# Order of the early loads of an adaLN/RWKV kernel on eight cores, and one and a half dummy matmuls fewer

## The chip, the cores and the metric

The kernel runs on the eight cores of one Trainium2 chip, each with its own share of the batch and no exchange between cores. The metric is the device time of the slowest core, in microseconds (us). Cores 0 to 3 are one die, cores 4 to 7 the other. Before the change the median of three runs is 46.0 us (45.7 to 46.08).

## The reference, cut to what matters

The input x is 16 x 256 x 128 (batch, length, features); each batch element is modulated by its own row of `L0_c`:

```python
mod = (silu(c) @ wmod).reshape(16, 6, 1, 128)
sa, ca, ga, sb, cb, gb = six parts of mod            # ga, gb: magnitude at least 0.25
h = layernorm(x) * (1 + ca) + sa
x = x + ga * rwkv_block(h)      # layernorm, time mix, k/v/r, wkv recurrence, @ att_wo, layernorm, channel mix
h = layernorm(x) * (1 + cb) + sb
x = x + gb * channel_mix(h)     # W_r, W_k, W_v with their own mixes mu_r, mu_k
```

The first thing computed is therefore the mean and variance of x and, beside it, the shift `sa` and the scale `ca`; they need x, the vector c and the first two of the six 128-column parts of `wmod`.

## The kernel before, in words

Each core has two batch elements (b = 0, 1). Features are the 128 partitions, the 256 time steps are columns, so an activation of one element is a 128 x 256 float32 tile. A matmul of TensorE shows in the trace as two weight loads and two passes. The order of the work on each engine is written out by hand: the lists of calls at the end of each block (`@block.tensor`, `@block.scalar`, `@block.vector`, `@block.gpsimd`, `@block.sync`) are the order in which the instructions are issued, and each engine executes its list in order; semaphores tie the engines together.

The early part, which the change touches, goes like this:

- **Loads.** SyncE (SP) issues `first_s` (x of element 0, 13 parameter vectors and c, 135.5 KB; semaphore x0), then `X1` (x of element 1, 128 KB; x1), then `mat[0]` (att_wk, att_wv, att_wr, 192 KB; mat0). Then it waits until `first_s` has landed and issues the later four modulation parts (`mod_rest`, 256 KB) and `mat[1]`, `mat[2]` (448 KB each). The first two modulation parts (128 KB, semaphore mod_in1) are issued by ScalarE, on its own queue, as the first thing in its block (line 513), ahead of its table load (line 514).
- **TensorE.** It begins with six 128 x 128 dummy matmuls of constants (lines 344 and 345) and one dummy of 64 columns (`warm(64)`, lines 196 to 198 and 346), into a bank that is overwritten later. Then come `centre1(0)` (x of element 0 minus its mean; line 206, waits for x0), `mod_scale` (line 211, waits for mod_in1 and for csilu), `centre1(1)` (line 206, waits for x1), `v1(0)` (variance, line 230), `mod_shift` (line 214), `v1(1)`, `yc(0)` (line 237), and so on; `vr_bias` (lines 242 and 243) is the first to need mat0, and `v2` (line 230, into bank_D) follows it.
- **c's branch.** When `first_s` lands, ScalarE takes exp(-c) (`ce`), VectorE makes silu(c) in three small steps (`csilu`, lines 553 to 560), `mod_scale` multiplies it with the modulation weights, and VectorE adds 1 (`scale1`, line 564). With scale1 and the squares of ScalarE (`sq1`) VectorE makes `XM` (line 583).
- **Onward.** From XM follow Z (line 588), H1 (line 610), and the first projection `k(0)`: the first matmul of line 201, into bank_B. GpSimd prepares the projections' weights (`fold`, lines 529 and 531) once mat0 has landed.

After k(0) come the wkv scans, the second layer norm, the channel mixes and the output: `x4(b, i)` writes X4 (line 758), and SP stores each element's 128 KB when its second half is ready (lines 187 to 190).

Of the kernel before, what the change touches and what calls it, by code (L numbers as in the profile page):

```python
# [5 lines left out]
F32 = mybir.dt.float32  # L6
# [4 lines left out]
B, L, D = 16, 256, 128  # L11
# [31 lines left out]
def build(nc, first, x1, mats, wmod, out):  # L43
    ctx = ExitStack()
    with ctx:
        def sb(name, *shape):
            return ctx.enter_context(nc.sbuf_tensor(name, [D, *shape], F32))

        def sems(prefix, names):
            return {n: ctx.enter_context(nc.semaphore(f"{prefix}_{n}")) for n in names.split()}  # L50

        mat = [sb(f"mat{n}", sum(WIDTH[w] for w in part)) for n, part in enumerate(WEIGHTS)]
        wmod_s = sb("wmod_s", 6 * D)
# [26 lines left out]
        def padded(name):  # L80
# [13 lines left out]
        bank = [{n: ctx.enter_context(nc.psum_tensor(f"bank_{n}{b}", [D, 2, L], F32)) for n in "ABCD"}  # L94
                for b in range(NB)]
# [68 lines left out]
        def upto(b, i):  # L164
            return b * PARTS + i + 1

        s = sems("s", "x0 x1 mat0 mat1 mat2 mod_in1 mod_rest store")
        t = sems("t", "mod_scale mod_shift modc vr_bias wo_c later xc v1 y v2 k v r den x2c x2 v3 kf0 kf1 rf f x3c v4 r2 k2 f2")
        a = sems("a", "ce decay sq1 ln1 rn1 sq2 ln2 rn2 zg vr_bias wo_c m2 m1 b2 a2 xe rc er lr rs ld rd sq3 ln3 rn3 tr"
                      " kr0 kr1 ks3 fc ef lf rf sq4 ln4 rn4 kr4 e2 l2 r2")  # L170
# [7 lines left out]
        @block.sync  # L178
        def _(sp):
            sp.dma_start(first_s[:, :], first).then_inc(s["x0"], 16)  # L180
            sp.dma_start(X1[:, :], x1).then_inc(s["x1"], 16)
            sp.dma_start(mat[0][:, :], mats[:, 0:AT[1]]).then_inc(s["mat0"], 16)
            sp.wait_ge(s["x0"], 16)
            sp.dma_start(wmod_s[:, 2 * D:], wmod[:, 2 * D:]).then_inc(s["mod_rest"], 16)
            sp.dma_start(mat[1][:, :], mats[:, AT[1]:AT[2]]).then_inc(s["mat1"], 16)
            sp.dma_start(mat[2][:, :], mats[:, AT[2]:AT[3]]).then_inc(s["mat2"], 16)
            for b in range(NB):
                sp.wait_ge(d["x4"], upto(b, PARTS - 1))
                sp.dma_start(out[:, b], X4[:, b]).then_inc(s["store"], 16)
            sp.wait_ge(s["store"], 16 * NB)  # L190

        @block.tensor
        def _(pe):
            mm = nc.tensor.matmul

            def warm(columns):
                mm(bank[1]["C"][:, :, :].rearrange("p a b -> p (a b)")[:, 0:columns], one,
                   nc.const_aps.tensor(1.0, (D, columns), F32), start=True, stop=True)

            def mixed(out_t, weight, h_now, h_before):  # L200
                mm(out_t, w_now[weight][:, :], h_now, start=True, stop=False)  # L201
# [139 lines left out]
                mm(f2_psum(b, i), w("W_v"), part_of(KS4, b, i), start=True, stop=True).then_inc(t["f2"], 1)  # L341

            one = nc.const_aps.tensor(1.0, (D, D), F32)
            for _ in range(6):
                mm(bank[1]["C"][:, 0, 0:D], one, one, start=True, stop=True)  # L345
            warm(64)
            pe.wait_ge(g["center"], 1)
            centre1(0), mod_scale(), centre1(1), v1(0), mod_shift(), v1(1), yc(0), mod_shift_centred(), yc(1)
            vr_bias(), v2(0), v2(1), mod2(), k(0), r(0), k(1), centre_wo(), val(0), r(1), den_bonus(0), val(1), den(0)
# [8 lines left out]
        def _(act):  # L358
# [151 lines left out]
                act.wait_ge(a["l2"], upto(b, i))  # L510
                ac(part_of(R2, b, i), part_of(L2, b, i), ACT.Exp, scale=-1.0).then_inc(a["r2"], 1)

            act.dma_start(wmod_s[:, 0:2 * D], wmod[:, 0:2 * D]).then_inc(s["mod_in1"], 16)
            act.preload_act_table_set(ACT_LN_EXP)  # L514
            ce_(), exp_decay(), sq1(0), sq1(1), ln1(0), rn1(0), ln1(1), rn1(1), sq2(0), sq2(1), zg(0), ln2(0), rn2(0)
            zg(1), ln2(1), vr_bias_columns(), rn2(1), rc(0), er(0), m2(0), xe(0), b2(0), m1(0), copy_wo(), a2(0)
# [309 lines left out]
```

## Time and profile before

The page and, unless a core is named, the rows are of core 2, the slowest by its span.

| what | value |
|---|---|
| the profiled execution's own time | 45.98 us |
| span of core 2, first to last instruction | 44.2 us |
| spans of the eight cores | 42.2 to 44.2 us |
| busy: TensorE passes (PE) | 37.6 us, 85% |
| busy: VectorE (DVE) | 32.0 us, 72% |
| busy: ScalarE (ACT) | 30.1 us, 68% |
| busy: GpSimd (POOL) | 4.8 us, 11% |
| share of the chain that ended last | PE 66%, ACT 14%, DVE 7% |

The page follows the slowest core. The time of the execution is 1.8 us more than that span, which is what lies around the first and last instruction. Busy shares are means over the whole span; for a change at the start the early part has to be read by itself, from the chain and the timeline.

### The profile page before, as it was taken

The page shows a single profiled execution, that of the slowest core. Times are in us where ns is not written, and L with a number is a line of the kernel's source. Part 1 is how long each engine was busy: PE and PEld are TensorE (multiplying, and loading weights), DVE is VectorE, ACT ScalarE, POOL GpSimd, SP SyncE. Part 2 cuts the span into 40 slices and gives each one's busy share as a digit, 9 for nine tenths or more (in the row PEclk, how much of TensorE's full clock was granted, in tenths as well). Part 3 has the DMA queues.
Part 4 walks back from the last instruction along what each step waited for, and adds up shares of the span by engine and source line. Part 5 has one row for each costly group of instructions (what it writes and reads, how often), then busy time and mean ns, then how long its engine had stood idle before and what let it go on. Part 6 is the DMA issues. An engine that isn't in the chain of part 4 may idle for free.

```text
span 44.2 us, 767 instructions; the slowest of 8 cores (42.2 to 44.2 us)
## 1 busy us (share of the span) xinstructions
PE 37.6 (85%) x210; PEld 32.0 (73%) x210; DVE 32.0 (72%) x112; ACT 30.1 (68%) x91; POOL 4.8 (11%) x17
## 2 busy tenths in 40 slices
PE   2999999898999999999789999999999999950000
PEld 3998789597888888635658879999989999720000
DVE  2205895949989999997797987958577899894000
ACT  0922488999079999999437799969757799960000
POOL 3500069200940000000000000000000000000000
PEclk9999999999999999999999999999999999999955
DMA  0497979960000000000000000000000000031300
GB/s 0 34 291 212 69 196 314 240 224 29 0 7 0 0 0 0 7 0 0 0 0 0 0 0 15 0 0 0 0 0 0 0 0 0 0 119 15 111 5 3
DMA packets 1300, 2.09 MB, mean 47 GB/s; under 512 B 144, under 2 KB 912, under 8 KB 1296
## 3 DMA queue, kind: packets, MB, share of 16 engines
q1 hardware_dynamic: 1152, 1.91, 16.9%
q10 hardware_dynamic: 144, 0.13, 0.9%
q8 instruction: 2, 0.03, 0.4%
q14 instruction: 2, 0.02, 0.1%
HBM read 1.78 MB, written 0.26 MB: 46 GB/s over the span
## 4 chain that ended last, share of the span: by engine, by line
PE 66%; ACT 14%; DVE 7%; issue 2%; DVEq 0%
PE bank_C L345 7%; PE bank_D L302 4%; PE bank_A L317 4%; PE bank_C L317 4%; PE bank_B L302 4%; PE bank_B L230 4%; PE bank_B L201 3%; PE bank_D L292 3%; PE bank_A L206 3%; PE bank_B L202 2%; PE bank_B L287 2%; PE bank_C L237 2%; PE bank_C L307 2%; PE bank_C L201 2%; PE bank_B L283 2%
## 5 line engine op out<-in xcount | busy, mean ns | idle before, releaser
L360 ACT ACTIVATE RN<-LV 128x256 f32<-128x256 f32 (+1 forms) x10 | 3.7, 373 | 0.2
L345 PE MATMUL bank_C<-const-float32-1.0 128*128 128x128 f32 x12 | 2.9, 432 | 0.8 <-PEq L820 0.8
L345 PEld LDWEIGHTS bank_C<-const-float32-1.0 128*128 128x128 f32 x12 | 2.6, 330 | 0.7 <-issue 0.7
L317 PE MATMUL bank_C<-KS,mat 128*128 128x128 f32 x16 | 3.1, 275 | 0.0
L317 PE MATMUL bank_A<-KS,mat 128*128 128x128 f32 x16 | 3.1, 275 | 0.0
L360 ACT ACTIVATE LV<-bank_B 128x256 f32<-128x256 f32 (+1 forms) x6 | 2.1, 342 | 1.4 <-PE bank_B L230 0.8
L230 PE MATMUL bank_B<-SQ,mean_of 128*128 128x256 f32 x8 | 2.7, 423 | 0.1
L718 DVE TENSOR_TENSOR KS<-KR 128x256 f32<-128x256 f32 x6 | 2.4, 420 | 0.5 <-ACT KR L360 0.5
L317 PEld LDWEIGHTS bank_A<-KS,mat 128*128 128x128 f32 x16 | 2.6, 192 | 0.1
L317 PEld LDWEIGHTS bank_C<-KS,mat 128*128 128x128 f32 x16 | 2.5, 192 | 0.1
L302 PE MATMUL bank_D<-MK,mat 128*128 128x256 f32 x8 | 2.1, 390 | 0.0
L514 ACT ACT_TABLE_LOAD x1 | 1.3, 1283 | 1.2 <-PEq L820 1.2
L302 PE MATMUL bank_B<-MK,mat 128*128 128x256 f32 x8 | 2.1, 379 | 0.0
L360 ACT ACTIVATE KR<-bank_D 128x512 f32<-128x512 f32 (+1 forms) x4 | 1.7, 432 | 0.5 <-PE bank_D L302 0.5
L230 PEld LDWEIGHTS bank_B<-SQ,mean_of 128*128 128x128 f32 x8 | 1.2, 188 | 1.2 <-ACT SQ L360 1.2
L360 ACT ACTIVATE RC<-bank_A,r_bias 128x256 f32<-128x256 f32 x2 | 0.9, 471 | 1.3 <-PE bank_A L202 1.3
L553 DVE TENSOR_SCALAR ce<-ce 128x2 f32<-128x2 f32 x1 | 0.2, 170 | 2.3 <-ACT ce L360 2.3
L302 PEld LDWEIGHTS bank_D<-MK,mat 128*128 128x128 f32 x8 | 1.4, 189 | 0.4 <-DVE MK L702 0.2
L292 PE MATMUL bank_D<-G,wo_c 128*128 128x256 f32 x4 | 1.4, 431 | 0.3 <-DVE G L683 0.3
L360 ACT ACTIVATE SQ<-bank_A 128x256 f32<-128x256 f32 x2 | 0.8, 384 | 1.3 <-PE bank_A L206 1.3
L738 DVE TENSOR_SCALAR H<-N,scale,shift 128x128 f32<-128x128 f32 x4 | 1.4, 346 | 0.3
L360 ACT ACTIVATE M<-ZETA 128x256 f32<-128x256 f32 x4 | 1.6, 403 | 0.0
(188 smaller groups left out, 119.7 us busy)
## 6 DMA issues: line engine op xcount, KB each, us to landing
mat<-mats SPq DMA_DIRECT2D x2, 448.0 KB, 6.3
wmod_s<-wmod SPq DMA_DIRECT2D x1, 256.0 KB, 4.1
out<-X SPq DMA_DIRECT2D x2, 128.0 KB, 2.6
mat<-mats SPq DMA_DIRECT2D x1, 192.0 KB, 4.1
first_s<-first SPq DMA_DIRECT2D x1, 135.5 KB, 2.7
wmod_s<-wmod ACTq DMA_DIRECT2D x1, 128.0 KB, 2.9
X<-x SPq DMA_DIRECT2D x1, 128.0 KB, 2.9
```

What stands on the lines that cost most here:

```text
L201: mm(out_t, w_now[weight][:, :], h_now, start=True, stop=False)
L202: return mm(out_t, w_before[weight][:, :], h_before, start=False, stop=True)
L206: mm(xc(b), center[:, :], x_in(b), start=True, stop=True).then_inc(t["xc"], 1)
L230: mm(into(b), mean_of[:, :], SQ[n][:, b, :], start=True, stop=True).then_inc(t[count], 1)
L292: mm(x2c(b), wo_c[:, :], G[:, b, :], start=False, stop=True).then_inc(t["x2c"], 1)
L302: ins = mm(hidden(b, pair)[:, i, :], w("ffn_wk", 2 * pair + i), MK[:, b, :], start=True, stop=True)
L317: ins = mm(f_psum(b, i), w("ffn_wv", j), KS[:, b, j, i * T:(i + 1) * T], start=j == 0, stop=j == KT - 1)
L345: mm(bank[1]["C"][:, 0, 0:D], one, one, start=True, stop=True)
L360: return nc.scalar.activation(out_t, source, func, **kw)
L514: act.preload_act_table_set(ACT_LN_EXP)
L718: ve.tensor_tensor(KS[:, b, j, :], KR[:, b, j, :], KR[:, b, j, :], ALU.mult).then_inc(d[f"ks{j}"], 1)
L738: ve.tensor_scalar(now_part(H4, b, i), part_of(N4, b, i), scale2[:, b:b + 1], shift2[:, b:b + 1], ALU.mult, ALU.add).then_inc(d["h4"], 1)
```

## The change

SP now issues the first two modulation parts itself, between `first_s` and `X1`; ScalarE issues no load any more. Five full dummies stand at TensorE's start in place of six, and the one of 64 columns is gone with its helper.

```diff
         def _(sp):
             sp.dma_start(first_s[:, :], first).then_inc(s["x0"], 16)
+            sp.dma_start(wmod_s[:, 0:2 * D], wmod[:, 0:2 * D]).then_inc(s["mod_in1"], 16)
             sp.dma_start(X1[:, :], x1).then_inc(s["x1"], 16)
             sp.dma_start(mat[0][:, :], mats[:, 0:AT[1]]).then_inc(s["mat0"], 16)
             sp.wait_ge(s["x0"], 16)
...
         def _(pe):
             mm = nc.tensor.matmul
-
-            def warm(columns):
-                mm(bank[1]["C"][:, :, :].rearrange("p a b -> p (a b)")[:, 0:columns], one,
-                   nc.const_aps.tensor(1.0, (D, columns), F32), start=True, stop=True)
...
             one = nc.const_aps.tensor(1.0, (D, D), F32)
-            for _ in range(6):
+            for _ in range(5):
                 mm(bank[1]["C"][:, 0, 0:D], one, one, start=True, stop=True)
-            warm(64)
             pe.wait_ge(g["center"], 1)
...
-            act.dma_start(wmod_s[:, 0:2 * D], wmod[:, 0:2 * D]).then_inc(s["mod_in1"], 16)
             act.preload_act_table_set(ACT_LN_EXP)
```

SyncE's own list, in the kernel before (`mat<-mats 128x384` is mat0; `wmod_s<-wmod 128x512` is mod_rest):

```order
L180 DMA first_s<-first 128x271
L181 DMA X<-x 128x256
L182 DMA mat<-mats 128x384
L184 DMA wmod_s<-wmod 128x512
L185 DMA mat<-mats 128x896
```

and in the changed one:

```order
L180 DMA first_s<-first 128x271
L181 DMA wmod_s<-wmod 128x256
L182 DMA X<-x 128x256
L183 DMA mat<-mats 128x384
L185 DMA wmod_s<-wmod 128x512
L186 DMA mat<-mats 128x896
```

The early modulation weights now stand second, and X1, mat0 and everything behind them one place further back on this queue.

TensorE's list from its start, in the kernel before (the two of line 206 are centre1(0) and centre1(1)):

```order
L345 MATMUL bank_C<-const-float32-1.0 128x128 x6
L197 MATMUL bank_C<-const-float32-1.0 128x64
L206 MATMUL bank_A<-first_s,center 128x256
L211 MATMUL bank_D<-csilu,wmod_s 128x64
L206 MATMUL bank_A<-X,center 128x256
L230 MATMUL bank_B<-SQ,mean_of 128x256
```

and in the changed one:

```order
L342 MATMUL bank_C<-const-float32-1.0 128x128 x5
L203 MATMUL bank_A<-first_s,center 128x256
L208 MATMUL bank_D<-csilu,wmod_s 128x64
L203 MATMUL bank_A<-X,center 128x256
L227 MATMUL bank_B<-SQ,mean_of 128x256
```

Only the dummies ahead of centre1(0) differ; the order of the real matmuls is the same.

## Rows read from the trace of the kernel before

**Rows 1.** Spans of two cores and their mean granted TensorE clock

```profile
core 1: 43.5 us, clock 1.000
core 7: 44.2 us, clock 1.000
```

**Rows 2.** Chain of waits, core 2, its start: start, length (us), what ran

```profile
0.78 2.90 PE bank_C L345 x12
3.68 0.32 PE bank_C L197 x2
4.00 0.74 PE bank_A L206 x2
```

**Rows 3.** Single passes of two lines, core 2: min/median/max ns, first and last start

```profile
L345 PE MATMUL bank_C<-const-float32-1.0 x12: 421/421/550, 0.8 to 3.3; 128*128 128x128 f32 x12
...
L317 PE MATMUL bank_A<-KS,mat x16: 272/275/275, 26.7 to 31.0; 128*128 128x128 f32 x16
```

**Rows 4.** Window 2.5 to 3.0, core 2: PE, PEld, DVE, ACT, POOL, PEclk, DMA share, GB/s

```profile
2.50:3.00 0.50, 0.50 (x4) 0.50 (x4) 0.00 (x0) 0.00 (x0) 0.00 (x0) 1.00 1.09 346
```

**Rows 5.** Timeline, core 2: start, length (us), engine, line, what, [idle before]

```profile
1.18 1.28 ACT L514 ACT_TABLE_LOAD   x1 [1.18 <-PEq L820]
...
3.46 0.20 ACT L360 ACTIVATE ce<-first_s 128x2 f32<-128x2 f32 x1 [0.99 <-DMA first_s<-first]
...
4.10 0.16 DVE L560 TENSOR_TENSOR csilu<-first_s,cs 128x2 f32<-128x2 f32 x1
...
10.38 0.70 PE L201 MATMUL bank_B<-H,att_wk_now 128*128 128x256 f32 x2 [0.18 <-DVE H L610]
```

**Rows 6.** Timeline, core 7

```profile
4.40 0.20 ACT L360 ACTIVATE ce<-first_s 128x2 f32<-128x2 f32 x1 [1.93 <-DMA first_s<-first]
...
4.51 0.67 PE L206 MATMUL bank_A<-first_s,center 128*128 128x256 f32 x2 [0.56 <-DMA first_s<-first]
...
11.23 0.70 PE L201 MATMUL bank_B<-H,att_wk_now 128*128 128x256 f32 x2 [0.18 <-DVE H L610]
```

**Rows 7.** Timeline, core 1

```profile
3.52 0.20 ACT L360 ACTIVATE ce<-first_s 128x2 f32<-128x2 f32 x1 [1.05 <-DMA first_s<-first]
...
3.79 1.17 PE L206 MATMUL bank_A<-first_s,center 128*128 128x256 f32 x2
...
11.54 0.70 PE L201 MATMUL bank_B<-H,att_wk_now 128*128 128x256 f32 x2 [0.18 <-DVE H L610]
```

**Rows 8.** Timeline, core 4

```profile
3.44 0.20 ACT L360 ACTIVATE ce<-first_s 128x2 f32<-128x2 f32 x1 [0.98 <-DMA first_s<-first]
...
6.95 0.37 POOL L529 TENSOR_SCALAR att_wk_now<-mat,first_s 128x128 f32<-128x128 f32 x1 [5.09 <-DMA mat<-mats]
...
7.38 0.28 PE L242 MATMUL bank_A<-first_s,mat 128*128 128x1 f32 x2
...
10.27 0.70 PE L201 MATMUL bank_B<-H,att_wk_now 128*128 128x256 f32 x2 [0.18 <-DVE H L610]
```

**Rows 9.** Timeline, core 2: SP's first two issues

```profile
0.74 0.38 SPq L180 DMA_DIRECT2D first_s<-first  x1
...
1.17 0.43 SPq L181 DMA_DIRECT2D X<-x  x1
```

**Rows 10.** DMA issues, core 2: queue, count, size, us from issue to landing

```profile
mat<-mats SPq DMA_DIRECT2D x1, 192.0 KB, 4.1
first_s<-first SPq DMA_DIRECT2D x1, 135.5 KB, 2.7
wmod_s<-wmod ACTq DMA_DIRECT2D x1, 128.0 KB, 2.9
X<-x SPq DMA_DIRECT2D x1, 128.0 KB, 2.9
```

**Rows 11.** Waits of SP's queue: us in total, times, longest; core 2, then core 4

```profile
SPq L45 <- DMA out<-X: 3.2, 1, 3.2
...
SPq L45 <- DMA out<-X: 1.4, 1, 1.4
```

## The prediction

> **What bounds the kernel now.** I read the spans of the cores first, then the chain of waits of the first microseconds, then the same stretch of the timeline on four cores. Two cores share the longest span, 44.2 us: core 2 and core 7 [rows 1]. The profiled execution took 45.98 us, so 1.78 us lie outside that span; the median of the runs is 46.0, the same. In the chain of core 2 the dummies run from 0.78 for 2.90 us, the short dummy adds 0.32, and only at 4.00 does the first real matmul, `centre1(0)`, come to its turn [rows 2]. Its input had landed before that: ScalarE's `ce`, which waits for the same load, starts at 3.46 [rows 5]. So for about half a microsecond dummies stand in front of real work. That is what the edit goes at, but it is not yet a gain: the other branch, c's, starts at the same landing, needs `ce` and `csilu` (4.10 plus 0.16, so 4.26) [rows 5] before `mod_scale`, and no dummy is in its way.
>
> The measure I use is therefore, for each core, the time from `ce` (first load landed) to the first pass of k(0), the end of the early part:
>
> - core 2: 10.38 - 3.46 = 6.92 us [rows 5]
> - core 4: 10.27 - 3.44 = 6.83 us [rows 8]
> - core 7: 11.23 - 4.40 = 6.83 us [rows 6]
> - core 1: 11.54 - 3.52 = 8.02 us [rows 7]
>
> Core 7 is the experiment that the profile makes for us: its load landed late, TensorE had finished all its dummies and sat idle for 0.56 us [rows 6], so nothing stood in front of `centre1(0)`. It still needed 6.83 us, as much as core 4, where the dummies were in the way. Core 1 is the other kind: its `centre1(0)` took 1.17 us where core 7's took 0.67 [rows 6, 7], half the rate, and it goes on like that for longer. The granted clock reads 1.00, the 2.4 GHz level, even in a window of dummies [rows 4]; the passes tell otherwise: twelve in 2.90 us [rows 2] are 242 ns each, and a pass of the same shape takes 421 ns by itself against 275 later [rows 3]. So the early stretch is run slowly, and the cores leave that state at times of their own, core 1 last of these four.
>
> **The change, part by part.**
>
> *Dummies.* One full dummy is 2.90 / 6 = 0.48 us, the short one 0.32 [rows 2]; without them TensorE is free at 4.00 - 0.80 = 3.20. It cannot start then: the load lands at 3.46, and from `ce` to the first pass core 7 shows 0.11 [rows 6]. So `centre1(0)` starts at 3.57 in place of 4.00, 0.43 earlier on core 2, and 3.63 in place of about 4.00 on core 1, 0.37. What arrives at k(0) is less. On core 2 c's branch binds next: the gain is at most 6.92 - 6.83 = 0.09. On core 7 it is 0, on core 1 up to 0.37, since there TensorE itself is the bound. Taken for the slowest: 0.0 to 0.1.
>
> *The load order.* `first_s` is issued at 0.74 and lands 2.7 us later; the modulation weights, from ScalarE's queue at the same moment, 2.9 later [rows 9, 10]. The two move together and land 0.2 us apart. With the second behind the first, `first_s` may land sooner: 128 KB at the 346 GB/s of that window [rows 4] take 0.38 us, which is the upper bound; the lower bound is 0, if the 2.7 us are latency and not transfer, and a loss is excluded, since nothing is put ahead of `first_s`. I take 0.2, nearer to the upper half than to nothing because the two landings lie so close together. This is the term that counts, since both branches start at that landing and every core has it.
>
> The Trainium skill ("DMA: Bandwidth & Descriptors", Queues, rings and completion order) says that a DMA engine goes round robin between the queues that have work for it, packet by packet; by that rule the two loads share the engines and the whole 0.38 us would come back, for a sum of 45.5 us. The trace agrees so far as the landings of the two are 0.2 us apart; it does not show what `first_s` takes alone.
>
> *What moves back.* The modulation weights are issued 0.43 us later (1.17 in place of 0.74) [rows 9], in X1's old place; X1 landed 2.9 after its issue there [rows 10], at 4.07. `mod_scale` needs csilu too, at 4.26 less 0.2: hidden, with nothing to spare if `first_s` gains all 0.38 (then about 0.2 us is lost again). X1, one place back, lands at about 4.5; `centre1(1)` stands behind `mod_scale` and cannot start before about 4.5: hidden, at worst 0.1 lost. mat0 lands some 0.43 us later. It is tightest on core 4: there GpSimd gets it at 6.95 and TensorE's `vr_bias` runs at 7.38 [rows 8]; with the first 0.43 later and the second 0.2 earlier, TensorE would wait 0.2 us there. Core 4 has time, being far from the slowest; on core 2 mat0 lands 4.1 after its issue [rows 10], about 1 us earlier than core 4's. SP's four issues still end before the landing it waits for, so the later loads are not put off. On ScalarE the table load (1.28 us from 1.18) [rows 5] begins 0.4 earlier and ends well before `ce` at 3.46: no gain, no loss. VectorE and GpSimd have no instruction changed.
>
> *The sum.* Core 2: 0.09 + 0.2 = 0.29; core 7: 0.2. The slower of the two keeps 45.98 - 0.25 = about **45.7 us**; in this case alone 45.55 to 45.9.
>
> **The rivals.**
>
> *A, the larger gain.* The slowest core of other executions is one like core 1, where TensorE is the bound until it runs fast. Such a core takes the 0.37 from the dummies and the load's 0.38: 46.0 - 0.75 = 45.2 us. For it: core 1 reached k(0) last of the four, at 11.54. Against it: its span, 43.5, was still below core 7's [rows 1], and what is done earlier at half rate is worth only half where the rate then rises at the same moment as before.
>
> *B, slower.* TensorE idles between the last dummy and the landing, and on a core whose load lands late this delays the rise of the clock. Place: core 7, where the idle 0.56 us would be 0.80 more, 1.36. Price: with `centre1(0)` and what follows at the slow rate the way from `ce` to k(0) is core 1's 8.02 and not 6.83, so 1.19 us: 45.98 + 1.19 = 47.2 us. It decides as soon as one core of eight does so. For it: work before `centre1(0)` was without a gap on cores 1, 2 and 4. Against it: core 7's gap of 0.56 did no harm, its `centre1(0)` was at the fast rate [rows 6]; and most cores get a gap of only 0.3. The Trainium skill ("TensorE: Matmul & The Clock Gate", What's actually happening) has it that the throttled state is the default and that activity releases the throttle: the rule speaks against the edit, and stands behind this rival.
>
> *C, nothing.* The landing of `first_s` stays at 2.7 us after its issue, and the slowest core is one like core 7, or is made slowest by its last store: SP waits 3.2 us for it on core 2 and 1.4 on core 4 [rows 11], which no part of this edit touches. Then 46.0 us. The chain's start speaks for it as much as for my forecast.
>
> *D, a wait in place of a wait.* mat0 or X1, one place back, holds TensorE at `vr_bias` or `centre1(1)` for 0.2 to 0.4 us on a slow core and takes back the gain: 46.0 to 46.2 us.
>
> **How the numbers follow.** My forecast 0.37, A 0.22, B 0.16, C 0.20, D 0.05. A measurement of this kernel tells about 1% (0.46 us) from no change. Faster by over 1%, below 45.54: A, 0.22. Slower, above 46.46: B, 0.16. Within: 0.62. The range runs from just under A's 45.2 to 46.7, which takes in the bounds of both terms, C, D and a part of B where the loss is half its price; B in full is left out.
>
> **What would show it.** In the profile of the changed kernel `centre1(0)` starts 0.1 us after `ce` on every core, and TensorE shows a gap before it; if there is no gap, the dummies were not in the way. `ce` on most cores at about 3.25 in place of 3.45 to 3.5 shows the load term right; at 3.45 it is zero. From `ce` to k(0) stays at 6.8 to 6.9 on cores with a fast `centre1(1)`; a core well over 8 shows B. A wait of `mod_scale` or `vr_bias` for a DMA shows D. The forecast is wrong if the slowest core's time from `ce` to k(0) changes by more than a few tenths, or if the last store's wait grows or shrinks.

## The result and the profile after

The changed kernel takes 48.0 us, median of four runs (47.07 to 49.03), against 45.95 (45.7 to 46.08) of the kernel before in four runs on the same chip. The ratio is 1.0258, 95% interval 1.018 to 1.0336; it comes from the undisturbed runs alone (47.07 and 47.13), which leaves out the two long ones of the changed kernel (48.91 and 49.03). So it is slower, by 1.2 us in the shorter runs; how far the 3 us of the longer ones belong to the change is only in part clear (see e2). The forecast was 45.7 us, with a range up to 46.7.

The profiled execution took 47.13 us. Spans and mean granted clock of four of its cores, the longest among them (before: [rows 1]):

```profile
core 1: 43.1 us, clock 0.991
...
core 4: 45.4 us, clock 1.000
core 5: 43.1 us, clock 0.983
...
core 7: 45.0 us, clock 0.981
```

The cores have come apart: three (1, 3 and 5) take 43.1 to 43.4 us, within the 42.2 to 44.2 of before, and five take 44.6 to 45.4. The chain of waits of core 4, the slowest (start, length, what ran), says where it begins:

```profile
1.65 3.55 DMA X<-x
5.24 1.22 PE bank_A L203 x2
6.46 0.85 PE bank_B L227 x2
...
12.59 0.70 PE bank_B L198 x2
```

In the chain of before the dummies ran straight into `centre1(0)` [rows 2]. Now the chain's early piece is the transfer of X1: 3.55 us, 8% of the span, and TensorE's `centre1(1)` (now line 203) waits for it. The timeline of the same core (start, length, engine, line, what, [idle before]):

```profile
2.96 0.20 ACT L356 ACTIVATE ce<-first_s 128x2 f32<-128x2 f32 x1 [0.94 <-DMA first_s<-first]
...
3.07 1.19 PE L203 MATMUL bank_A<-first_s,center 128*128 128x256 f32 x2
4.06 0.53 PE L208 MATMUL bank_D<-csilu,wmod_s 128*128 128x64 f32 x2
5.24 1.22 PE L203 MATMUL bank_A<-X,center 128*128 128x256 f32 x2 [0.66 <-DMA X<-x]
6.26 1.06 PE L227 MATMUL bank_B<-SQ,mean_of 128*128 128x256 f32 x2
...
12.59 0.70 PE L198 MATMUL bank_B<-H,att_wk_now 128*128 128x256 f32 x2 [0.28 <-DVE H L605]
```

`ce` starts 0.48 us earlier than before [rows 8]. But TensorE idles 0.66 us for X1, and what follows runs at half the rate: 1.22 us for a `centre1`, where core 7 of before shows 0.67 for one [rows 6]. Core 5 of the same execution:

```profile
3.04 1.17 PE L203 MATMUL bank_A<-first_s,center 128*128 128x256 f32 x2
4.53 0.43 PE L208 MATMUL bank_D<-csilu,wmod_s 128*128 128x64 f32 x2 [0.31 <-DMA wmod_s<-wmod]
5.40 0.70 PE L203 MATMUL bank_A<-X,center 128*128 128x256 f32 x2 [0.44 <-DMA X<-x]
...
11.09 0.70 PE L198 MATMUL bank_B<-H,att_wk_now 128*128 128x256 f32 x2 [0.18 <-DVE H L605]
```

It waits for X1 too, and until later (5.40), but its `centre1(1)` takes 0.70 us: the full rate. From the start of `centre1(1)` to k(0) it needs 5.69 us, core 4 needs 7.35. That difference of 1.66 us is the change's main loss, and this length, **centre1(1) to k(0)**, is the measure for all that follows: with TensorE at the full rate from `centre1(1)` on it is 5.63 to 5.8 us in every kernel here that keeps the order of the work, and it is longer the later the rate rises. On the eight cores of before it is 5.63 to 6.47 (core 1); after the change 5.69 on the three short cores and 7.35 to 7.65 on the five others.

The DMA issues of core 4 after the change (queue, count, size, us to landing):

```profile
mat<-mats SPq DMA_DIRECT2D x1, 192.0 KB, 3.9
first_s<-first SPq DMA_DIRECT2D x1, 135.5 KB, 2.2
wmod_s<-wmod SPq DMA_DIRECT2D x1, 128.0 KB, 2.4
X<-x SPq DMA_DIRECT2D x1, 128.0 KB, 3.5
```

Over the eight cores `first_s` now lands 2.1 to 2.5 us after its issue (before 2.7 to 3.6), X1 3.3 to 4.0 (before 2.7 to 3.6) and is issued 0.48 later besides. The last store, by the waits of SP's queue on core 4, took more than the 1.4 us of before [rows 11]:

```profile
SPq L45 <- DMA out<-X: 2.2, 1, 2.2
```

Core 4's own account closes: `ce` 0.48 us earlier; from `ce` to `centre1(1)` 2.28 in place of 1.19, +1.09; from there to k(0) 7.35 in place of 5.64, +1.71; from k(0) to the end 32.8 in place of 31.9, +0.88, of which the last store's wait is 0.8. Sum +3.20, its span's growth from 42.2 to 45.4. The slowest core grew less, from 44.2 to 45.4: core 2 of before had early work as fast as core 4's, and was slowest by its store wait of 3.2 us [rows 11].

### The profile page after: what moved, and what is told of

Its sections match the earlier page's. It is cut to its first block, busy times and chain, and to the rows that moved or that the text cites. A ratio compares the mean times of both kernels' runs of the same rounds, so it can differ in the third digit from the quotient of the medians.

```text
span 45.4 us, 759 instructions; the slowest of 8 cores (43.1 to 45.4 us)
## 1 busy us (share of the span) xinstructions
PE 39.1 (86%) x206; PEld 32.8 (72%) x206; DVE 32.2 (71%) x112; ACT 30.2 (67%) x91; POOL 5.0 (11%) x17
## 4 chain that ended last, share of the span: by engine, by line
PE 59%; ACT 14%; DMA 8%; DVE 7%; issue 2%; SPq 2%; DVEq 0%
DMA X<-x 8%; PE bank_B L227 6%; PE bank_D L299 4%; PE bank_A L314 4%; PE bank_C L314 4%; PE bank_B L299 4%; PE bank_B L198 3%; PE bank_D L289 3%; PE bank_A L203 3%; PE bank_B L199 2%; PE bank_C L234 2%; PE bank_B L284 2%; PE bank_C L198 2%; PE bank_C L304 2%; PE bank_D L270 2%
## 5 line engine op out<-in xcount | busy, mean ns | idle before, releaser
L227 PE MATMUL bank_B<-SQ,mean_of 128*128 128x256 f32 x8 | 3.6, 546 | 0.1
L227 PEld LDWEIGHTS bank_B<-SQ,mean_of 128*128 128x128 f32 x8 | 1.8, 261 | 1.1 <-ACT SQ L356 0.9
L203 PE MATMUL bank_A<-X,center 128*128 128x256 f32 x2 | 1.2, 714 | 0.7 <-DMA X<-x 0.7
L583 DVE TENSOR_TENSOR Z<-bank_C,RN 128x256 f32<-128x256 f32 x2 | 0.8, 425 | 1.1 <-PE bank_C L234 1.1
## 6 DMA issues: line engine op xcount, KB each, us to landing
first_s<-first SPq DMA_DIRECT2D x1, 135.5 KB, 2.2
```

Source lines behind the costliest of these rows:

```text
L203: mm(xc(b), center[:, :], x_in(b), start=True, stop=True).then_inc(t["xc"], 1)
L227: mm(into(b), mean_of[:, :], SQ[n][:, b, :], start=True, stop=True).then_inc(t[count], 1)
```

## The experiments

Two questions: is it the late X1 or TensorE's idling that costs, and which half of the change brings it. Of each kernel the table gives the median and range, the median of before on the same chip in brackets, and from the profiled execution, over eight cores, the gaps of TensorE that came before its rate rose, when X1 landed after its issue, and centre1(1) to k(0).

| kernel | us (before) | gaps, us | X1 lands after | centre1(1) to k(0) |
|---|---|---|---|---|
| before, first profile | 45.95 | none | 2.7-3.6 | 5.63-6.47 |
| after | 48.02, 47.07-49.03 (45.95) | 0.31-1.18 ahead of centre1(1) | 3.3-4.0 | 5.69-7.65 |
| e1: loads alone | 48.33, 47.3-50.22 (46.3) | up to 0.98, same place | 3.8-4.5 | 5.68-7.76 |
| e2: dummies alone | 49.35, 47.68-50.03 (46.3) | 0.34-1.12 ahead of centre1(0) | 2.7-3.5 | 6.57-7.92 |
| e3: two dummies behind mod_scale | 47.98, 46.96-48.35 (46.3) | up to 0.92, scattered | 3.6-4.5 | 5.70-7.39 |
| e4: X1 second, wmod third | 52.01, 49.02-52.63 (46.3) | 0.47-1.71 ahead of mod_scale | 2.2-3.4 | 5.64-7.65 |
| e5: X1 on ScalarE's queue | 48.88, 47.6-49.49 (45.6) | 0.30-0.94 ahead of centre1(0) | 2.9-3.5 | 6.60-8.05 |
| e6: nothing behind X1 | 49.64, 48.93-51.53 (45.6) | up to 1.09 | 2.6-3.9 | 5.68-8.29 |
| e7: only mat0 behind X1 | 49.32, 48.94-49.7 (45.6) | up to 0.52 | 3.0-3.6 | 5.68-8.16 |
| e8: wmod behind the table load | 46.1, 45.27-46.26 (45.6) | 0.28 on one core | 2.6-3.5 | 5.63-6.25 |
| e9: seven dummies | 45.89, 45.5-46.75 (45.96) | none | 2.6-3.4 | 5.64-6.26 |
| e10: X1 on ScalarE's queue, before's dummies | 45.8, 45.25-46.85 (45.96) | none | 2.7-3.3 | 5.64-6.36 |
| e11: element 1 moved back | 51.55, 51.19-52.12 (45.96) | others, up to 0.47 | 3.1-4.1 | order changed |
| e12: after, ten dummies | 46.53, 45.94-47.13 (45.96) | none | 3.5-4.2 | 5.63-5.91 |

Core 7 of before idled 0.56 us ahead of `centre1(0)` [rows 6], but its rate had risen already: its short dummy was faster than on the seven other cores and ended at 3.95 in place of 4.00, and its `centre1(0)` took 0.67. The short dummy of core 7, then of core 4:

```profile
3.47 0.48 PE L197 MATMUL bank_C<-const-float32-1.0 128*128 128x64 f32 x2
...
3.47 0.53 PE L197 MATMUL bank_C<-const-float32-1.0 128*128 128x64 f32 x2
```

"None" leaves out what is under 0.15 us. For e1 and e4 to e8 there is no ratio; they are compared by medians and ranges.

**e1, the loads alone.** The new order of the loads with before's six and a half dummies:

```diff
-            for _ in range(5):
+            for _ in range(6):
                 mm(bank[1]["C"][:, 0, 0:D], one, one, start=True, stop=True)
+            warm(64)
```

> The load order of the changed kernel with the six and a half dummies of the kernel before. Theory 1 (X1, third on SyncE's queue, lands late, and the idle of TensorE while it waits for it puts off the rise of its rate on most cores): X1 lands at 5.1 to 5.6 us as in the changed kernel, centre1(1) starts no earlier than that, and the time is 46.8 to 48 us, since the dummies end at 4.0 and not 3.2 but the wait for X1 is still 0.3 us or more. Theory 2 (the missing dummies alone put off the rise): back to 45.7 to 46.2 us.

Measured 48.33 us; its eight runs are 47.3 to 50.22, the eleven of before on that chip 45.68 to 47.67. TensorE has no gap ahead of `centre1(0)`, but the wait for X1 stays. The chain of its slowest core, core 4:

```profile
1.64 4.47 DMA X<-x
6.16 1.22 PE bank_A L207 x2
```

X1 lands 4.47 us after its issue, TensorE idles 0.88 us, and goes on at half the rate. Four cores (0, 1, 2, 6) took 5.68 us from centre1(1) to k(0), though they idled 0.29 to 0.98 too, four took 7.44 to 7.76. By the medians the order of the loads alone costs 2 us, as much as the whole change.

**e2, the dummies alone.** Before's loads, five dummies:

```diff
-            for _ in range(6):
+            for _ in range(5):
                 mm(bank[1]["C"][:, 0, 0:D], one, one, start=True, stop=True)
-            warm(64)
```

> The loads of the kernel before with five dummies. Theory 1 (the load order is the cause): X1 lands at about 4.1 us, TensorE idles for 0.3 us at most, 45.7 to 46.2 us. Theory 2 (the dummies are the cause): first matmuls at the slow rate until 8 us or later on several cores, 47 us or more.

Measured 49.35 us, ratio 1.0398, interval 1.0315 to 1.0481. Here X1 is never late: it lands 2.7 to 3.5 us after its issue at 1.17. The core with the smallest gap, core 5:

```profile
3.48 0.20 ACT L359 ACTIVATE ce<-first_s 128x2 f32<-128x2 f32 x1 [1.01 <-DMA first_s<-first]
3.59 1.19 PE L206 MATMUL bank_A<-first_s,center 128*128 128x256 f32 x2 [0.34 <-DMA first_s<-first]
...
4.89 1.17 PE L206 MATMUL bank_A<-X,center 128*128 128x256 f32 x2
...
12.27 0.70 PE L201 MATMUL bank_B<-H,att_wk_now 128*128 128x256 f32 x2 [0.18 <-DVE H L609]
```

`centre1(0)` starts 0.11 us after `ce`, as forecast, and the gap of 0.34 ahead of it is enough: `centre1(1)` still takes 1.17, and k(0) comes at 12.27 against 10.35 to 10.80 on cores 2, 6 and 5 of before, whose `ce` starts at 3.46 to 3.71. All eight cores rise late (6.57 to 7.92 from `centre1(1)` to k(0)). The half that the forecast booked as a gain of 0.0 to 0.1 us loses 4% by itself.

This run also shows the second loss. Windows of its slowest core, core 0 (span 47.7): length, PE, PEld, DVE, ACT, POOL busy, granted clock, DMA share, GB/s:

```profile
12.00:13.00 1.00, 0.72 (x7) 0.64 (x7) 0.64 (x2) 1.00 (x4) 1.00 (x3) 1.00 0.00 0
13.00:14.00 1.00, 1.00 (x3) 0.82 (x4) 0.93 (x8) 0.53 (x4) 0.12 (x1) 0.52 0.00 0
14.00:15.00 1.00, 1.00 (x4) 0.82 (x3) 0.30 (x2) 0.00 (x0) 0.00 (x0) 0.50 0.00 0
...
16.00:17.00 1.00, 1.00 (x5) 0.85 (x4) 0.53 (x2) 0.35 (x1) 0.00 (x0) 0.77 0.00 0
```

The granted clock falls to 0.50, the 1.2 GHz level, from 13 us, and is back at 1.00 from 17. Core 0 needs 34.8 us from k(0) to its end, core 2 of the same execution 32.9: the fall costs 1.9 us. That is also the distance between the changed kernel's profiled run, 47.13, and its longest, 49.03, in which two cores have spans of 47.2 us at a mean clock of 0.964. A mean below 0.97 is found on 53 of 368 cores' executions (14%) of the kernels with gaps (after, e1 to e7, e11), on 7 of 256 (3%) of e8, e9, e10 and e12, and on 13 of 424 (3%) of before. So the fall is not this change's alone; it was several times as frequent in the kernels with gaps. The count is rough: on core 6 of e4 the low mean comes from the last microseconds, where TensorE has no work. That the gaps cause the fall is not shown: of the nine profiled cores that fell in the midst of the work, seven had risen late, but core 7 of e6 and core 3 of e8 early.

**e3, the second gap filled.** After, with two dummies between `mod_scale` and `centre1(1)`:

```diff
-            centre1(0), mod_scale(), centre1(1), v1(0), mod_shift(), ...
+            centre1(0), mod_scale(), fill(2), centre1(1), v1(0), mod_shift(), ...
```

> The changed kernel with two more full dummies (0.97 us at the slow rate) between mod_scale and centre1(1), so that TensorE works while X1 is on its way. Theory 1a (idle puts off the rise): X1 still lands at 5.1 to 5.6, but the rate rises by 7 us at the latest on every core, and the time falls to 45.8 to 46.5. Theory 1b (only the wait for X1 costs, and the slow stretch has another cause): no gain, 47 us or more, since the dummies hide nothing else.

Measured 47.98 us, ratio 1.0277 (1.0138 to 1.0417): no better than after's. Six cores reached k(0) at 11.4 to 12.4, two at 13.4. On core 2 the modulation weights landed 4.2 us after their issue, so `mod_scale`, ahead of the filling, made a gap of 0.92 that nothing filled; on core 4 X1 came 4.3 after its issue, 0.44 behind the filling. Core 6 had no gap of 0.15 us at all and still took 6.52 us from `centre1(1)` to k(0). This run did not settle the question.

**e4, X1 in second place, the modulation weights third.**

```diff
             sp.dma_start(first_s[:, :], first).then_inc(s["x0"], 16)
-            sp.dma_start(wmod_s[:, 0:2 * D], wmod[:, 0:2 * D]).then_inc(s["mod_in1"], 16)
             sp.dma_start(X1[:, :], x1).then_inc(s["x1"], 16)
+            sp.dma_start(wmod_s[:, 0:2 * D], wmod[:, 0:2 * D]).then_inc(s["mod_in1"], 16)
```

> The changed kernel with SyncE's second and third load exchanged: first_s, X1, early modulation weights, mat0. If it is the third place on the queue that is late, the modulation weights land at 5.1 to 5.6 us, mod_scale waits for them, and the time is as that of the changed kernel or worse, 47 us or more. If it is X1 itself (its rows, its place in memory), X1 lands late in second place as well and the weights by 4.2.

Measured 52.01 us, the worst. The profiled execution is its shortest, 49.02, so what makes the others longer (up to 52.63, with single cores at 49 to 51 us) is not seen. DMA issues of core 0:

```profile
X<-x SPq DMA_DIRECT2D x1, 128.0 KB, 2.2
wmod_s<-wmod SPq DMA_DIRECT2D x1, 128.0 KB, 4.2
```

Both have 128 KB. X1 in second place lands in 2.2 to 3.4 us, the modulation weights in third in 3.2 to 4.5; after the change it was the other way round, 2.2 to 3.3 for the weights and 3.3 to 4.0 for X1. It is the third place on the queue that is late, not the tensor in it. `mod_scale` now waits up to 1.71 us, and both elements hang on it.

**e5, X1 from ScalarE's queue.** After, with ScalarE issuing X1 ahead of its table load and SP the rest:

```diff
-            sp.dma_start(X1[:, :], x1).then_inc(s["x1"], 16)
...
+            act.dma_start(X1[:, :], x1).then_inc(s["x1"], 16)
             act.preload_act_table_set(ACT_LN_EXP)
```

> The changed kernel with X1 issued by ScalarE, ahead of its table load, and no longer by SyncE (first_s, early modulation weights, mat0 there). Place theory (the third load on one queue lands late, whatever it is): X1 lands by 3.9 us, mat0 takes 4 us or more from its issue, first_s is back at 2.7 or more after its issue since a second queue moves beside it; TensorE has no wait at centre1(1), and what gap there is stands between the five dummies and first_s. Bytes theory (what is moved after some 300 KB is late, whatever the queue): the load that is moved last of the three is late. The time on the place theory: 46.5 to 48, as with the dummies alone, because the gap ahead of centre1(0) is there again.

Measured 48.88 us. X1 is no longer late (2.9 to 3.5 us), nothing waits for it, and yet centre1(1) to k(0) is 6.60 to 8.05 on all cores. The gap has moved to the front, as on core 4:

```profile
3.55 1.19 PE L202 MATMUL bank_A<-first_s,center 128*128 128x256 f32 x2 [0.30 <-DMA first_s<-first]
```

`first_s` lands at 2.7 to 3.3 again, as before the change: its gain is gone as soon as ScalarE's queue issues a load too. With five dummies that leaves a gap of 0.30 to 0.94.

**e6 and e7, what stands behind X1.** After; in e6 SP waits for X1 before it issues mat0 and the rest, in e7 mat0 stays ahead of that wait:

```diff
             sp.dma_start(X1[:, :], x1).then_inc(s["x1"], 16)
+            sp.wait_ge(s["x1"], 16)                  # e6
             sp.dma_start(mat[0][:, :], mats[:, 0:AT[1]]).then_inc(s["mat0"], 16)
-            sp.wait_ge(s["x0"], 16)                  # e6, e7
+            sp.wait_ge(s["x1"], 16)                  # e7
```

> The changed kernel with SyncE waiting for X1 before it issues mat0 and everything behind it, so that nothing is queued behind X1. If what is queued behind holds X1 up, X1 lands 2.2 to 2.9 us after its issue, at 3.9 to 4.5. If X1's third place on the queue is the cause, it lands 3.5 us or more after its issue, as in the changed kernel.

> The changed kernel with SyncE waiting for X1 in place of first_s before the later modulation weights and the two large matrices; mat0 stays ahead. If the early issue of the later loads (at 2.95 us in place of 3.45) holds X1 up, X1 lands by 4.5 us. If mat0 or the place on the queue does, X1 stays at 5.0 to 5.6.

Measured 49.64 and 49.32 us (three and two runs). Without anything behind it X1 still lands 3.5 to 3.9 us after its issue on seven cores of e6; in e7 3.0 to 3.6. So the load is not held up by mat0 behind it. One core of e6, core 1, had X1 after 2.6 us, and shows what the forecast had in mind:

```profile
3.43 1.19 PE L203 MATMUL bank_A<-first_s,center 128*128 128x256 f32 x2 [0.18 <-DMA first_s<-first]
4.42 0.53 PE L208 MATMUL bank_D<-csilu,wmod_s 128*128 128x64 f32 x2
4.74 1.17 PE L203 MATMUL bank_A<-X,center 128*128 128x256 f32 x2
...
11.03 0.70 PE L198 MATMUL bank_B<-H,att_wk_now 128*128 128x256 f32 x2 [0.18 <-DVE H L605]
```

No wait for X1, and 6.29 us from centre1(1) to k(0). These two kernels also hold what speaks against a simple rule. In e7 core 2 had only gaps of about 0.1 us and yet took 8.07 us from centre1(1) to k(0), the longest but one there; core 0 had the same start and took 5.69. So even short gaps can do it, and whether one does differs from core to core.

**e8, the modulation weights behind the table load.** Before, with ScalarE's load written behind its table load:

```diff
-            act.dma_start(wmod_s[:, 0:2 * D], wmod[:, 0:2 * D]).then_inc(s["mod_in1"], 16)
             act.preload_act_table_set(ACT_LN_EXP)
+            act.dma_start(wmod_s[:, 0:2 * D], wmod[:, 0:2 * D]).then_inc(s["mod_in1"], 16)
```

> The kernel before, with the six and a half dummies, and with ScalarE issuing the early modulation weights after its table load and not ahead of it. If first_s's early landing in the changed kernel comes from having the engines to itself, it lands at 2.95 to 3.1 us here too, with X1 in second place behind it. The weights land at 4.2 to 4.6, hidden behind centre1(0) or a little late. Since the dummies end at 4.0 anyway, the time should be 45.6 to 46.3 if the weights are in time, and above 46.5 if TensorE has a gap at mod_scale on cores whose rate has not risen yet.

Measured 46.1 us, before 45.6 with ranges that overlap. The edit did not do what it was meant to. Timeline of core 2:

```profile
0.74 1.28 ACT L513 ACT_TABLE_LOAD   x1 [0.74 <-PEq L820]
...
0.77 0.39 ACTq L514 DMA_DIRECT2D wmod_s<-wmod  x1
```

The load is issued at 0.77 on all eight cores (0.76 on one), while the table load runs, and not behind its end at 2.02; in the kernel before it was 0.73. So nothing moved, `first_s` landed after 2.6 to 3.4 us as before, and whether a later issue of the other load would let it land sooner was not tested. All cores took 5.63 to 6.25 us from centre1(1) to k(0), core 1 too, with its gap of 0.28 at 4.0.

**e9, seven dummies.** Before, with half a dummy more, which end at 4.11:

```diff
-            for _ in range(6):
+            for _ in range(7):
                 mm(bank[1]["C"][:, 0, 0:D], one, one, start=True, stop=True)
-            warm(64)
```

> The kernel before with seven full dummies (ending at about 4.16 us) in place of six and the short one (4.0). Gap theory (a gap of TensorE ahead of the rise of its rate puts the rise off by 3 to 4 us): no core rises later than 7 us, the profile looks like the one before, 45.6 to 46.3 us. If the number of dummies matters in itself and not the gap, the rises come clearly earlier than with six and a half, all by 5 us, and the time falls below 45.4.

Measured 45.89 us over 12 runs, ratio 0.9983 (0.9936 to 1.003): the same. Core 2:

```profile
3.90 0.89 PE L206 MATMUL bank_A<-first_s,center 128*128 128x256 f32 x2
...
4.79 0.65 PE L206 MATMUL bank_A<-X,center 128*128 128x256 f32 x2
...
10.43 0.70 PE L201 MATMUL bank_B<-H,att_wk_now 128*128 128x256 f32 x2 [0.18 <-DVE H L609]
```

e2, before and e9 have the same loads and work, and differ only in the dummies: five, six and a half, seven. The times are 49.35, 46, 45.9: a step where the first gap opens, and flat beyond.

**e10, the new loads in part, without a gap.** Six and a half dummies; SP issues `first_s`, the modulation weights and mat0, ScalarE issues X1, written behind its table load:

```diff
-            sp.dma_start(X1[:, :], x1).then_inc(s["x1"], 16)
...
             act.preload_act_table_set(ACT_LN_EXP)
+            act.dma_start(X1[:, :], x1).then_inc(s["x1"], 16)
```

> Six and a half dummies as before; SyncE issues first_s, the early modulation weights and mat0, ScalarE issues X1 after its table load. If first_s lands 0.5 us sooner in the changed kernel because no second queue moves anything while it is on its way, it stays at 2.7 or more after its issue here, since ScalarE's queue is in use at 2.0 us. If only a load issued at the same moment delays it, it lands at 2.2. X1, issued at 2.05, lands at 4.7 to 5.0: a gap of 0.1 us or less at centre1(1) on most cores and 45.6 to 46.6 us.

Measured 45.8 us over 10 runs, ratio 1.0036 (0.9957 to 1.0116). The expected issue at 2.05 did not come about: as in e8 the load goes out at 0.77, lands 2.7 to 3.3 us later, at 3.5 to 4.1, and TensorE reaches it at 5.0 to 5.3 without a wait. `first_s` lands after 2.5 to 3.2 us, so there is nothing gained either. Apart from the place of the table load this is e5 with six and a half dummies in place of five, and the same loads take 45.8 us here and 48.88 there.

**e11, the order of the work fitted to a late X1.** After, with element 1's first steps moved behind element 0's on all engines; TensorE's line of it:

```diff
-            centre1(0), mod_scale(), centre1(1), v1(0), mod_shift(), v1(1), yc(0), mod_shift_centred(), yc(1)
+            centre1(0), mod_scale(), v1(0), mod_shift(), yc(0), mod_shift_centred(), centre1(1), v1(1), yc(1)
```

> The changed kernel (five dummies, all loads on SyncE) with the work on the second batch element moved behind that on the first, on all three engines: TensorE does mod_scale, v1(0), mod_shift, yc(0) before centre1(1), and v2(1) behind mod2. Gap theory: the wait for X1 goes (X1 is needed only at about 6.5 us), the gaps left are the short ones for the squares and XM of element 0, most cores rise by 7 us, and the time is 45.3 to 46.3. If the five dummies by themselves put the rise off, all cores stay slow to 8 us or more and the time is 47 or more.

Measured 51.55 us, ratio 1.1239 (1.1173 to 1.1306). The wait for X1 is gone, but now v1 waits for ScalarE's squares, 0.15 to 0.47 us at a time. The 45.3 to 46.3 us that the gap theory gave are missed by far. Five cores (2 to 6) had risen by 7.4 us, and four of them had spans of 43.4 to 43.7; cores 0 and 1 had 49.3 and 50.3. Core 1 is still at half the rate at k(0):

```profile
9.29 1.22 PE L227 MATMUL bank_B<-SQ,mean_of 128*128 128x256 f32 x2 [0.47 <-ACT SQ L356]
...
15.42 1.06 PE L198 MATMUL bank_B<-H,att_wk_now 128*128 128x256 f32 x2
...
19.69 0.68 PE L199 MATMUL bank_B<-H,att_wk_before 128*128 128x256 f32 x2
```

It had a gap of 0.11 us ahead of `centre1(0)` and none of 0.15 before 9.29; from there to 19.69 it worked without a gap, and only then rose. So a gap is not the whole account of when a core rises: what kept this one at half rate for ten microseconds of unbroken work was not found.

**e12, the decisive one: the changed kernel with ten dummies.**

```diff
-            for _ in range(5):
+            for _ in range(10):
                 mm(bank[1]["C"][:, 0, 0:D], one, one, start=True, stop=True)
```

> The changed kernel with ten full dummies at TensorE's start in place of five; its loads stay as they are (SyncE alone issues them, X1 third). The dummies end at about 4.6 to 5.6 us, so centre1(0) stands behind them, mod_scale's inputs are there when its turn comes, and centre1(1) comes to its turn at 5.4 or later, about when X1 lands (5.0 to 5.7): TensorE has hardly a gap from 0.78 to k(0). Theory (the gaps ahead of centre1(0) and of centre1(1) put off the rise of TensorE's rate; the late landing of X1 by itself costs only what it delays): every core is at the full rate by about 6.5, k(0) at 11.0 to 11.8 on all cores, none at 12.5 to 13, and the time is 46.0 to 46.6. Rival (the new order of the loads costs by itself: X1, mat0 and what lies behind them are late for the work of both elements): k(0) at 12 or later on cores whose rate has risen by 6.5 too, and the time stays at 47.3 or more. Second rival (a gap is harmless, and it is the cores' own moment of rise, whatever TensorE does): some cores still rise only at 8.7 to 9.1, as with the changed kernel, and the time stays at 47.5 to 48.5.

Measured 46.53 us (45.94 to 47.13), ratio 1.0072 (0.9993 to 1.0151). All loads are the changed kernel's, X1 lands even later (3.5 to 4.2 us after its issue). Core 6, its slowest:

```profile
0.78 4.61 PE L342 MATMUL bank_C<-const-float32-1.0 128*128 128x128 f32 x20 [0.78 <-PEq L815]
5.18 1.06 PE L203 MATMUL bank_A<-first_s,center 128*128 128x256 f32 x2
6.03 0.53 PE L208 MATMUL bank_D<-csilu,wmod_s 128*128 128x64 f32 x2
6.35 0.93 PE L203 MATMUL bank_A<-X,center 128*128 128x256 f32 x2
...
12.26 0.70 PE L198 MATMUL bank_B<-H,att_wk_now 128*128 128x256 f32 x2 [0.18 <-DVE H L605]
```

`centre1(0)` waits behind dummies for 1.4 to 2.2 us, and the kernel is still 1.5 us faster than with five (by the medians, on two chips whose times of before agree: 45.95 and 45.96; by the two ratios 0.9 us, and their intervals do not overlap). All cores take 5.63 to 5.91 us from centre1(1) to k(0), and none of 48 executions of a core has a mean clock below 0.97. k(0) comes at 11.4 to 12.3; four cores exceed the 11.8 that the theory gave, since `centre1(1)` comes to its turn up to 6.35. Both rivals fall for this kernel: the late loads cost nothing beyond their delay, and the cores do not rise at moments of their own whatever TensorE does.

**Together.** In the 40 profiled cores of before, e8, e9, e10 and e12 there is no gap of 0.15 us or more before the rise but one of 0.28 us, and centre1(1) to k(0) is 5.63 to 6.47. In the 64 of after and e1 to e7 it is up to 8.29, and over 6.5 in 41 of them. Three times the same loads were run with too few dummies to reach the first operand and with enough of them: 49.35 and 45.9 us (e2, e9), 48.88 and 45.8 (e5, e10), 48.0 and 46.5 (after, e12). No version tried is faster than before.

## Why the prediction was wrong

The changed kernel was forecast at 45.7 us and took 48.0, past the range's end at 46.7. Step by step:

- **The measure of the paths, ce to k(0), and core 7 as its experiment.** This is the root of the error. Core 7 idled 0.56 us [rows 6], and I took its unharmed 6.83 us for proof that a gap is harmless. But its rate had risen before the gap, as its 64-column dummy shows (0.48 us where core 4's took 0.53, the rows below the table of the experiments). Its gap tells nothing of one before the rise; e2, with gaps of 0.34 to 1.12 before it, shows that: 7.99 to 9.34 us from ce to k(0) on all eight cores.
- **Dummies.** Booked as 0.0 to 0.1 us gained, with no bound below nothing. The start of `centre1(0)` was right (0.11 after `ce`, 0.16 on one core), but the 0.43 and 0.37 us were too large even as a shift: 4.00 is the chain's figure, and in the timeline `centre1(0)` of before starts at 3.79 on cores 1 [rows 7] and 2, so it would be 0.16 and 0.22. The term itself, measured alone in e2, is a loss of 4%, 1.8 us. The dummies were a bridge over the wait for `first_s`, not work in the way.
- **The load order.** 0.2 us, at most 0.38. Measured: `ce` at 3.03 on the mean of the eight cores in place of 3.68, 0.65 sooner. The sign was right and the bound was wrong. By the Trainium skill's rule of round robin ("DMA: Bandwidth & Descriptors", Queues, rings and completion order) it would have been 0.38, by an estimate from the 346 GB/s of [rows 4]; the measurement decides, and it is more. Whether the load was slowed by the other queue or by a second load issued at the same moment stays open: wherever ScalarE issued one, it went out at 0.73 to 0.77. None of it reached the end.
- **What moves back, X1.** Here the second term failed: "lands at about 4.5 ... hidden, at worst 0.1 lost". I carried X1's 2.9 us from before over to its new place. It landed 3.3 to 4.0 after its issue at 1.65, so at 4.95 to 5.65. [rows 10] held a warning: mat0, the third on the queue, had 4.1 for its 192 KB. Its delay by itself is small, `centre1(1)` starting at 5.36 in place of 5.01 on the mean; the gap it opens (0.31 to 1.18 us) goes with a late rise on five cores, 0.40 to 0.70 there, which costs 1.66 to 1.96 (7.35 to 7.65 against 5.69).
- **What moves back, the rest.** The modulation weights were hidden on six cores; on cores 1 and 5 `mod_scale` waited 0.18 and 0.31. mat0, forecast 0.43 later, came earlier on core 4: GpSimd had it at 6.19, not 6.95 [rows 8]; `vr_bias` waited nowhere.
- **The rivals.** B had the right mechanism, a gap that delays the rise, and 0.16 was too little for it. Its place was wrong: not core 7 with a late `first_s`, but every core, and after the change at `centre1(1)`. Its price of 1.19 us was too low: 1.7 to 2.0 for the late rise alone in the changed kernel, and 1.9 more where the clock falls again (e2, core 0). D named the place, `centre1(1)`, with a price of 0.2 to 0.4, the wait without its consequence. The Trainium skill's rule that the default is throttled and activity releases it ("TensorE: Matmul & The Clock Gate", What's actually happening) stood behind B, and the runs agree: with before's loads five dummies give a late rise and seven an early one, with the changed loads ten an early one on every core. Core 1 of e11, at half rate through unbroken work from 9.29 to 19.69, does not fit the rule, and there the measurement stands against it.

## What to carry to other kernels

Matmuls of constants at this kernel's start had to last until the first real operand was there on the slowest core, and the real work behind them should not wait again before the rate has risen. Too many are cheaper than too few: half a dummy more cost nothing that could be measured (e9), three and a half more, with the later loads, 0.3 us by the ratio and 0.6 by the medians (e12), while a gap cost a core up to 2.6 us on its way to k(0) (e6, 8.29 against 5.68). Where a load is issued is read from the trace, not from its place in the program (e8, e10). Before taking "it idled and nothing happened" as proof, see from the lengths of its passes whether the engine had risen already. A load that moves to third place on its queue has to be priced by what stood third before, not by its own duration in second place.

## What was unexpected of the hardware

- The granted clock reads 1.00 in the first microseconds in all thirteen kernels' profiles beside before's, while a 256-column product takes 1.17 to 1.22 us in place of 0.65 to 0.70. Only the later fall is in the record (0.50 from 13 to 16 us). The early state is seen from lengths alone.
- Gaps of 0.3 us were enough to lose 2 us, but not on every core: of the eight cores of the changed kernel, core 4 idled 0.66 us and rose late, core 3 idled 1.18 us and rose before 5.7. Core 1 of e11 rose only at 19.7, ten microseconds after its last gap. What decides there is open.
- With all early loads on one queue the third landed 3.2 to 4.5 us after its issue (e4, e1, after), in whichever order they stood; with nothing behind it (e6) it was 3.5 to 3.9 on seven cores and 2.6 on one, so the load behind it is not the cause, and what the cause is was not found.
- `first_s`, 135.5 KB, landed after 2.1 to 2.5 us on 54 of 64 cores of the kernels in which SP alone issued loads (2.6 to 2.8 on the other ten), and after 2.5 to 3.6 where ScalarE's queue issued one too.
- A load written behind ScalarE's table load does not wait for it: it was issued at 0.76 to 0.78 on all 16 cores of e8 and e10, with the table load running from 0.74 for 1.28 us.
